# First layer of an image kernel: when an image's statistics are taken and its last blocks loaded

## The chip, the cores and the metric

The kernel runs on one core of a Trainium2 chip. The metric is device time in microseconds (us) for one execution of the whole program. Before the change three runs gave 17787.79, 17788.97 and 17808.69 us, a median of 17788.97.

## The reference

The input is a batch of 8 images of 64 channels and 192 by 192 pixels, in float32. Two layers follow one another. The diff touches the first alone, which is, for each image `x`:

```python
h = group_norm(x, gn1_w, gn1_b)            # needs mean and variance of the whole image, by group of 8 channels
xf = rfft2(h)                              # 2D transform; only 32 x 32 modes are kept
o  = two small complex layers on the modes, gelu between them
h  = irfft2(o) + h + x
residual = h
h  = group_norm(h, gn2_w, gn2_b)
feats = gelu(c1(h, fe_w, fe_b))            # c1 is a 1 x 1 convolution over the channels
shared = sum over 2 of gelu(c1(feats, shared_w)) / 2
gate   = top 4 of 16 experts, from the mean of feats over the image (a small network, softmax)
out    = shared + sum over the 4 chosen of gelu(c1(feats, expert_w)) * gate + residual
```

The second layer is a selective state space scan over all pixels of the batch as one sequence, with a convolution ahead of it and a layer norm behind it.

## The kernel before

The program is written with one instruction stream for each engine, and semaphores between them. `layer0` takes one image after the other, in hardware loops over the images. An image has two copies on the chip. `xh` holds rows for the transform, in 8 chunks of 8 channels (1152 KB, two DMAs each), in five buffers: two of their own (chunks 0, 1, 5, 6) and three that lie in `arena` (chunks 2, 3, 4, 7). `big` holds the whole image with channels on the partitions (64 channels times two halves of the image), in 9 blocks of 2048 columns (two DMAs of 512 KB each); these loads are called x0 to x8 here. `big` later takes the output too.

For one image the stages are:

- Row transform (L380): for each of 8 chunks TensorE makes two halves of 16 matmuls (32 records each in the trace), one in a PSUM bank that ScalarE copies out (L542) and one in a bank that VectorE copies out (L653). TensorE uses four banks in turn, so chunk i+2 needs the copies of chunk i.
- Column transform (L389): 32 pairs of matmuls. Behind the first quarter TensorE waits for the image's mean and variance (`mv_done`, set by the aggregate L667), behind the second for the next step of the group norm.
- Statistics (L639): 48 `bn_stats` instructions on VectorE, one for 384 columns of `big`, then one aggregate (L667).
- Mixing of the modes (L405, L406, L416), column inverse (L431), row inverse (L441) with VectorE adding the result to `big` (L702), second group norm, `feats` (L464, L577).
- Convolutions: 108 uses, each of 4 matmuls (L512), a gelu on ScalarE (L599) and an accumulation into `big` on VectorE (L780). Uses 0 to 35 are the shared ones, the rest those of the experts. They go in six groups of three pixel pairs, all four experts for a group before the next group.

Before the change the 48 statistics of an image are taken in two places. The first 18 (`STAT_EARLY`) need x0 to x3 (`X_FIRST`), counted by the semaphore `x_loaded[0]`, and stand in the convolutions of the image before it, one behind each use from use 84 (`STAT_AT`) on. The first image's stand ahead of the loop. The other 30 stand between the copies L653 of the row transform: those that x0 to x3 suffice for behind copies 0 and 1, the rest behind copies 2 to 7, after one wait for x4 to x8 (`x_loaded[1]`). The last image has its own copy of VectorE's code, without early statistics.

All DMAs of the layer are issued by SP on one queue, in the order written in `image` under `@block.sync` (L316 to L345): rows 5, 6 and 7 of the image, each when its buffer is free; next image's rows 0 and 1; then for each group of pairs the stores of `big` to `u_dram` (L331), six DMAs of 256 KB, with rows 2, 3 or 4 of the next image where a store frees their part of `arena`, then a wait until the group before it is stored, and the loads of those blocks of `big` that are then free. By that rule x0 goes out after group 1, x1 and x2 after group 2, x3 after group 3, x4 and x5 after group 4, x6 after group 5. Behind the last group a wait for its stores follows, and x7 and x8 go out, ahead of the rows 5 of the next image.

Of the kernel before, what the change touches and what calls it, by code (L numbers as in the profile page):

```python
# [24 lines left out]
PAD = 3  # L25
# [81 lines left out]
DVE_GATE_AT = {"attend": 9, "spread": 13, "rank": 16, "weigh": 19, "normalise": 23, "pick": 27}  # L107
XLOAD = 2048
N_XLOAD = COLS // XLOAD
X_FIRST = 4  # L110
STAT_EARLY = 18
STAT_AT = 84
STAT_FIRST = X_FIRST * XLOAD // ROW2
ROWS_AT = 8192
ROW_BUFS = 5
# [2 lines left out]
def layer0(nc, semaphores, d, x, u_dram):  # L118
# [6 lines left out]
    with ExitStack() as ctx:  # L125
# [3 lines left out]
        def sem(name):  # L129
            return semaphores.enter_context(nc.semaphore("f_" + name))  # L130
# [98 lines left out]
        x_loaded = [sem(f"x_loaded{i}") for i in range(2)]  # L229
        X_LOADS = (X_FIRST, N_XLOAD - X_FIRST)  # L230
        u_stored = [sem(f"u_stored{i}") for i in range(2)]
        pad_stored = sem("pad_stored")
        a1_ready, a1_act, a1_dve = sem("a1_ready"), sem("a1_act"), sem("a1_dve")
        a2_ready, a2_p, a2_q = sem("a2_ready"), sem("a2_p"), sem("a2_q")
        gdve = sem("gdve")
# [35 lines left out]
        def _(sp):  # L271
# [30 lines left out]
            def load_rows(b, i):  # L302

                for hh in range(2):
                    sp.dma_start(xh[i % ROW_BUFS][:, hh, :, :],
                                 x[bass.ds(b, 1), i * CHC:(i + 1) * CHC, hh * HALF:(hh + 1) * HALF, :]
                                 .rearrange("b c p w -> p (b c) w")).then_inc(xh_loaded[i % ROW_BUFS], 16)
# [8 lines left out]
            def image(b, last):  # L316
                for i in range(ROW_BUFS, N_CHC):
                    sp.wait_ge(a1_ready, b * (2 * N_CHC) + 2 * (i - ROW_BUFS + 1))
                    load_rows(b, i)
                if not last:  # L320
                    sp.wait_ge(a1_ready, b * (2 * N_CHC) + 2 * (ROW_BUFS + 1))
                    load_rows(b + 1, 0)
                    sp.wait_ge(conv_done, b * TOP_K + TOP_K)
                    load_rows(b + 1, 1)
                loaded = 0
                for g in range(PAIRS // ROUND):
                    for k in range(ROUND):
                        p = g * ROUND + k
                        wait_summed(sp, b, max(u for u in range(USES) if USE[u][0] == p))
                        for hh in range(2):  # L330
                            sp.dma_start(u_dram[:, bass.ds(b * (2 * COLS) + (PAD + hh * COLS + p * 2 * PIX), 2 * PIX)],  # L331
                                         big[hh * IMG_C:(hh + 1) * IMG_C, p * 2 * PIX:(p + 1) * 2 * PIX]).then_inc(u_stored[g % 2], 16)
                        if not last and p in rows_free:
                            load_rows(b + 1, rows_free[p])
                    if not last and g > 0:
                        sp.wait_ge(u_stored[(g - 1) % 2], b * (PAIRS * 16) + (g - 1) // 2 * (ROUND * 32) + ROUND * 32)
                        while (loaded + 1) * XLOAD <= g * ROUND * 2 * PIX:
                            load_x(b + 1, loaded)
                            loaded += 1
                if not last:  # L340
                    sp.wait_ge(u_stored[1], b * (PAIRS * 16) + PAIRS * 16)
                    while loaded < N_XLOAD:
                        load_x(b + 1, loaded)
                        loaded += 1

            sp.wait_ge(w_ready, 1)
            sp.dma_start(u_dram[:, 0:PAD], st[0:IMG_C, 0, 0:PAD]).then_inc(pad_stored, 16)
            for i in range(ROW_BUFS):
                load_rows(0, i)
            for i in range(N_XLOAD):  # L350
                load_x(0, i)
            with sp.Fori(0, B - 1) as b:
                image(b, False)
            image(B - 1, True)
            for i in range(2):
                sp.wait_ge(u_stored[i], PAIRS * 16 * B)
            sp.wait_ge(pad_stored, 16)

        @block.tensor
        def _(pe):  # L360
# [248 lines left out]
        def _(dve):  # L609
# [28 lines left out]
            def statistics(i):  # L638
                dve.bn_stats(st[:, i, :], big[:, i * ROW2:(i + 1) * ROW2]).then_inc(bn_done, 1)  # L639

            def image(b, last):
                own = [0]

                def step(ins):
# [2 lines left out]
                    ins.then_inc(gdve, 1)  # L647
                    dve.wait_ge(gdve, b * STEPS + own[0])

                done = STAT_EARLY  # L650
                for i in range(N_CHC):
                    dve.wait_ge(a1_ready, b * (2 * N_CHC) + 2 * i + 2)
                    dve.tensor_copy(y_w[:, 1, :, :, i * CHC:(i + 1) * CHC].rearrange("p y r c -> p c r y"),  # L653
                                    ps[2 * (i % 2) + 1][0:HALF, :].rearrange("p (c r y) -> p c r y", c=CHC, r=2)).then_inc(a1_dve, 1)
                    if i == 2:
                        dve.wait_ge(x_loaded[1], b * (32 * X_LOADS[1]) + 32 * X_LOADS[1])

                    upto = STAT_EARLY + (STAT_FIRST - STAT_EARLY) * (i + 1) // 2 if i < 2 else \
                        STAT_FIRST + (N_ROW2 - STAT_FIRST) * (i - 1) // (N_CHC - 2)
                    while done < upto:  # L660
                        statistics(done)
                        done += 1

                dve.wait_ge(bn_done, b * N_ROW2 + N_ROW2)
                own[0] += 1
# [103 lines left out]
                    dve.tensor_reduce(conv_b[:, SHARED:CONVS], prod_b[:, :, :], AX.X, ALU.add).then_inc(pick_done, 1)  # L769

                gate_step = {"attend": attend, "spread": spread, "rank": rank, "weigh": weigh, "normalise": normalise, "pick": choose}
                done = 0
                for use, (p, e) in enumerate(USE):
                    dve.wait_ge(g_done, b * USES + use + 1)
                    before = [u for u in range(use) if USE[u][0] == p]
                    if before:
                        wait_summed(dve, b, before[-1])
                    at = 2 * (use % SLOTS)
                    h = big[:, 2 * p * PIX:2 * (p + 1) * PIX]
                    dve.scalar_tensor_tensor(h, ps_all[:, at:at + 2, :].rearrange("p t x -> p (t x)"),  # L780
                                             1 / SHARED if e < SHARED else gate[:, e - SHARED:e - SHARED + 1],
                                             h, ALU.mult, ALU.add).then_inc(acc_done, 1)
                    for name, at in DVE_GATE_AT.items():
                        if at == use:
                            gate_step[name]()
                            assert name != "pick" or own[0] == STEPS, own[0]
                    if not last and use >= STAT_AT:
                        if done == 0:
                            dve.wait_ge(x_loaded[0], b * (32 * X_LOADS[0]) + 64 * X_LOADS[0])
                        if done < STAT_EARLY:  # L790
                            statistics(done)
                            done += 1
                assert last or done == STAT_EARLY, done

            dve.wait_ge(x_loaded[0], 32 * X_LOADS[0])
            for i in range(STAT_EARLY):
                statistics(i)
            with dve.Fori(0, B - 1) as b:
                image(b, False)
            image(B - 1, True)  # L800

        @block.gpsimd
        def _(pool):
# [729 lines left out]
```

## Time and profile before

One execution was profiled. It took 17798.74 us, its span from the first to the last instruction is 17797.0 us, and 1.7 us lie around the span.

| | before |
|---|---|
| median of the runs | 17788.97 us |
| profiled execution | 17798.74 us |
| its span | 17797.0 us |
| mean granted TensorE clock | 0.943 |
| TensorE busy | 15385.0 us (86%) |
| VectorE busy | 16325.8 us (92%) |
| ScalarE busy | 11495.0 us (65%) |
| GpSimd busy | 14901.1 us (84%) |
| DMA | 3743.82 MB, mean 210 GB/s |

The page divides the span into 40 equal slices. GpSimd is idle in the first six and busy in the rest, which are the second layer's; the first layer takes roughly the first sixth of the span. Engines are PE (TensorE matmuls), PEld (TensorE weight loads), DVE (VectorE), ACT (ScalarE), POOL (GpSimd) and SP, which issues the DMAs. The granted clock is given as a share: 1.00 is 2.4 GHz and 0.50 is 1.2 GHz.

### The profile page before, as it was taken

How to read it: one execution, taken by the hardware profiler on the slowest of the kernel's cores; microseconds unless marked ns; L12 is line 12 of the kernel's file. 1: busy time of each engine (PE TensorE's matmuls, PEld its weight loads, DVE VectorE, ACT ScalarE, POOL GpSimd, SP SyncE). 2: the span in 40 equal slices, each digit the busy share in tenths (PEclk: the TensorE clock that was granted, in tenths of full speed). 3: DMA queues.
4: the chain of work that ended last, by engine and by line, in shares of the span. 5: the costliest groups of instructions: out<-in, count | busy, mean ns of one | idle time of the engine just before them, and what ended most of it. 6: DMA issues, size and time to landing. Idle time of an engine off the chain costs nothing. (4 is left out here: it accounts for less than half of the span.)

```text
span 17797.0 us, 270849 instructions
## 1 busy us (share of the span) xinstructions
PE 15385.0 (86%) x77068; PEld 5387.7 (30%) x77068; DVE 16325.8 (92%) x10849; ACT 11495.0 (65%) x12325; POOL 14901.1 (84%) x6820
## 2 busy tenths in 40 slices
PE   7888787888888888888888888888888888888888
PEld 4554453222222222222222222222222222222222
DVE  5556656999999999999999999999999999999999
ACT  4466556666666666666666666666666666666666
POOL 0000002999999999999999999999999999999999
PEclk9888888999999999999999999999999999999999
DMA  3322332777777777777777777777777777777776
GB/s 88 90 65 66 96 94 78 236 238 239 238 238 239 237 238 237 239 238 236 240 238 236 240 237 238 241 237 238 238 238 239 236 239 239 236 240 238 238 240 219
DMA packets 1188450, 3743.82 MB, mean 210 GB/s; under 512 B 156768, under 2 KB 257232, under 8 KB 1178960
## 3 DMA queue, kind: packets, MB, share of 16 engines
q1 hardware_dynamic: 1188176, 3740.25, 65.9%
q8 instruction: 162, 2.65, 0.1%
q14 instruction: 112, 0.92, 0.0%
HBM read 3550.89 MB, written 188.74 MB: 210 GB/s over the span
## 5 line engine op out<-in xcount | busy, mean ns | idle before, releaser
L1405 POOL TENSOR_TENSOR m_hc<-m_h,m_hc 128x1024 f32<-128x1024 f32 x4608 | 10821.0, 2401 | 12.4 <-DVE m_h L1385 10.8
L1385 DVE TENSOR_TENSOR_SCAN m_h<-m_decay,m_h,m_slots 128x1024 f32<-128x1024 f32 x3168 | 7262.8, 2329 | 0.1
L1120 PE MATMUL m_y_ps<-m_hc,m_ident 64*64 64x512 f32 x36864 | 4691.6, 625 | 2.1 <-POOL m_hc L1405 2.1
L1322 ACT ACTIVATE m_decay<-m_delta,m_a_neg 128x1024 f32<-128x1024 f32 x3168 | 3500.5, 1140 | 627.1 <-DVE m_h L1385 591.2
L1369 DVE TENSOR_TENSOR m_slots<-m_du,m_slots 128x1024 f32<-128x1024 f32 x3168 | 3740.4, 1213 | 158.3 <-PE m_slots L1112 154.0
L1414 POOL TENSOR_TENSOR m_bsb<-m_du,m_bsb 128x1024 f32<-128x1024 f32 x1440 | 3484.8, 2420 | 162.6 <-DVE m_du L1396 162.1
L1112 PE MATMUL m_slots<-m_parts,m_sel 96*128 96x512 bf16 x6336 | 2074.2, 412 | 1521.7 <-DVE m_h L1385 1480.1
L1385 DVE TENSOR_TENSOR_SCAN m_h<-m_slots,m_h,m_bsb 128x1024 f32<-128x1024 f32 x1440 | 3343.8, 2322 | 0.0
L1317 ACT ACTIVATE m_slots<-m_delta,m_a_neg 128x1024 f32<-128x1024 f32 x1440 | 1607.4, 1116 | 2562.0 <-DVE m_h L1385 2562.0
L819 POOL TENSOR_TENSOR f_xh<-f_exp_w,f_pick 128x1024 f32<-128x1024 f32 x32 | 60.9, 1904 | 2691.9 <-DVE f_conv_b L769 2690.0
L1120 PEld LDWEIGHTS m_y_ps<-m_hc,m_ident 64*64 64x64 f32 x36864 | 1203.2, 135 | 2587.4 <-issue 2587.3
L1112 PEld LDWEIGHTS m_slots<-m_parts,m_sel 96*128 96x128 bf16 x6336 | 388.8, 98 | 4231.7 <-DVE m_h L1385 3599.8
L512 PE MATMUL f_ps<-f_arena,f_conv_w 64*64 64x512 f32 x6912 | 987.5, 650 | 336.3 <-DVE f_big L780 239.1
L599 ACT ACTIVATE f_ps<-f_ps,f_conv_b 128x1024 f32<-128x1024 f32 x864 | 931.7, 1088 | 391.2 <-PE f_ps L512 362.4
L1263 ACT ACTIVATE m_delta<-m_proj 128x1024 f32<-128x1024 f32 x288 | 295.0, 1024 | 805.6 <-PE m_proj L1165 805.6
L780 DVE SCALAR_TENSOR_TENSOR f_big<-f_ps,f_gate,f_big 128x1024 f32<-128x1024 f32 x576 | 710.9, 1276 | 52.0 <-ACT f_ps L599 47.6
L1222 ACT ACT_TABLE_LOAD x581 | 745.4, 1283 | 14.9 <-DVE m_w_skip L1361 4.6
L1139 PE MATMUL m_proj<-m_u,m_w_convA 128*128 128x512 f32 x1152 | 649.1, 645 | 119.5 <-DVE m_du L1396 103.2
L1161 PE MATMUL m_proj<-m_e_plus,m_ident 128*128 128x512 f32 x1152 | 685.1, 680 | 7.0 <-ACT m_e_plus L1259 7.0
L1242 ACT ACTIVATE m_e_abs<-m_proj,m_dt_b 128x1024 f32<-128x1024 f32 x288 | 321.0, 1115 | 526.6 <-PE m_proj L1155 526.6
L1162 PE MATMUL m_proj<-m_e_abs,m_ident 128*128 128x512 f32 x1152 | 624.8, 625 | 0.0
L1164 PE MATMUL m_proj<-m_du,m_ident 128*128 128x512 f32 x1152 | 624.0, 625 | 0.0
(229 smaller groups left out, 17318.0 us busy)
## 6 DMA issues: line engine op xcount, KB each, us to landing
m_hc<-c_scratch SPq DMA_DIRECT2D x4608, 512.0 KB, 5.8
m_bsb<-b_scratch SPq DMA_DIRECT2D x1440, 512.0 KB, 4.7
m_u<-u_scratch SPq DMA_DIRECT2D x288, 256.8 KB, 4.0
m_u<-u_scratch SPq DMA_DIRECT2D x288, 256.5 KB, 3.6
f_big<-in_x_dram SPq DMA_DIRECT2D x144, 512.0 KB, 9.6
u_scratch<-f_big SPq DMA_DIRECT2D x288, 256.0 KB, 3.8
m_ures<-u_scratch SPq DMA_DIRECT2D x576, 128.0 KB, 4.5
out_dram<-m_ost SPq DMA_DIRECT2D x576, 128.0 KB, 2.3
```

The lines of the kernel that those rows point to most:

```text
L512: mm = pe.matmul(ps[2 * (use % SLOTS) + t][hh * IMG_C:(hh + 1) * IMG_C, :], conv_w[rows, e, rows], feats[rows, (2 * p + hh) * PIX:(2 * p + ...
L599: act.activation(v, v, ACT.Gelu, bias=conv_b[:, e:e + 1]).then_inc(g_done, 1)
L780: dve.scalar_tensor_tensor(h, ps_all[:, at:at + 2, :].rearrange("p t x -> p (t x)"), 1 / SHARED if e < SHARED else gate[:, e - SHARED:e - ...
L1112: mm = pe.matmul(slots[:, n % 2, j * TOK:(j + 1) * TOK], sel[:, j * NS + n, :], parts[q][:, :], start=True, stop=True)
L1120: mm = pe.matmul(y_ps[j * C:(j + 1) * C, r, :], ident[r * C:(r + 1) * C, r * C:(r + 1) * C], hc[r * C:(r + 1) * C, n % RING, j * TOK:(j + ...
L1222: act.preload_act_table_set(name)
L1317: act.activation(slots[:, n % 2, :], delta[q][:, :, :].rearrange("p j t -> p (j t)"), ACT.Exp, scale=a_neg[:, n:n + 1]).then_inc(expy_done, 1)
L1322: act.activation(decay[:, n % A_RING, :], delta[q][:, :, :].rearrange("p j t -> p (j t)"), ACT.Exp, scale=a_neg[:, n:n + 1]).then_inc(exp_ ...
L1369: dve.tensor_tensor(slots[:, n % 2, :], du[q][:, :, :].rearrange("p j t -> p (j t)"), slots[:, n % 2, :], ALU.mult).then_inc(dbu_done, 1)
L1385: dve.tensor_tensor_scan(h[:, n, :], a, b, h[:, n, MAC - 1:MAC], ALU.mult, ALU.add).then_inc(scan_done, 1)
L1405: pool.tensor_tensor(hc[:, n % RING, :], h[:, n, :], hc[:, n % RING, :], ALU.mult).then_inc(hc_done, 1)
L1414: pool.tensor_tensor(b, du[q][:, :, :].rearrange("p j t -> p (j t)"), b, ALU.mult).then_inc(dbuy_done, 1)
```

## The change

All 48 statistics of an image are taken in its own transform. VectorE waits for x0 to x6 ahead of the first copy (`X_FIRST` is 7 now), takes up to 7 statistics behind each copy until the 37 that x0 to x6 suffice for are done, waits for x7 and x8 behind the last copy, and takes the remaining 11. The early statistics in the convolutions and ahead of the loop are gone, and VectorE runs one loop over all 8 images.

SP issues x7 and x8 of an image among its rows 5, 6 and 7: rows 5, a wait for the last group's stores of the image before, x7, rows 6, x8, rows 7. They no longer stand at the end of the image before. For the first image x0 to x6 go out ahead of the loop. The store of the three padding columns counts on `u_stored[1]`, and the counts that others wait for grow by 16.

```diff
-X_FIRST = 4
-STAT_EARLY = 18
-STAT_AT = 84
+X_FIRST = 7
+X_LATE = N_XLOAD - X_FIRST
...
                 for i in range(ROW_BUFS, N_CHC):
                     sp.wait_ge(a1_ready, b * (2 * N_CHC) + 2 * (i - ROW_BUFS + 1))
                     load_rows(b, i)
+                    if i == ROW_BUFS:
+                        sp.wait_ge(u_stored[1], b * (PAIRS * 16) + 16)
+                    if i - ROW_BUFS < X_LATE:
+                        load_x(b, X_FIRST + i - ROW_BUFS)
...
                 if not last:
-                    sp.wait_ge(u_stored[1], b * (PAIRS * 16) + PAIRS * 16)
-                    while loaded < N_XLOAD:
-                        load_x(b + 1, loaded)
-                        loaded += 1
+                    assert loaded == X_FIRST, loaded
...
-            sp.dma_start(u_dram[:, 0:PAD], st[0:IMG_C, 0, 0:PAD]).then_inc(pad_stored, 16)
+            sp.dma_start(u_dram[:, 0:PAD], st[0:IMG_C, 0, 0:PAD]).then_inc(u_stored[1], 16)
             for i in range(ROW_BUFS):
                 load_rows(0, i)
-            for i in range(N_XLOAD):
+            sp.wait_ge(u_stored[1], 16)
+            for i in range(X_FIRST):
                 load_x(0, i)
...
-                done = STAT_EARLY
+                done = 0
+                dve.wait_ge(x_loaded[0], b * (32 * X_LOADS[0]) + 32 * X_LOADS[0])
                 for i in range(N_CHC):
                     dve.wait_ge(a1_ready, b * (2 * N_CHC) + 2 * i + 2)
                     dve.tensor_copy(y_w[:, 1, :, :, i * CHC:(i + 1) * CHC].rearrange("p y r c -> p c r y"),
                                     ps[2 * (i % 2) + 1][0:HALF, :].rearrange("p (c r y) -> p c r y", c=CHC, r=2)).then_inc(a1_dve, 1)
-                    if i == 2:
-                        dve.wait_ge(x_loaded[1], b * (32 * X_LOADS[1]) + 32 * X_LOADS[1])
-
-                    upto = STAT_EARLY + (STAT_FIRST - STAT_EARLY) * (i + 1) // 2 if i < 2 else \
-                        STAT_FIRST + (N_ROW2 - STAT_FIRST) * (i - 1) // (N_CHC - 2)
-                    while done < upto:
+                    while done < min(STAT_FIRST, (i + 1) * 7):
                         statistics(done)
                         done += 1
+                dve.wait_ge(x_loaded[1], b * (32 * X_LOADS[1]) + 32 * X_LOADS[1])
+                while done < N_ROW2:
+                    statistics(done)
+                    done += 1
...
-                    if not last and use >= STAT_AT:
-                        if done == 0:
-                            dve.wait_ge(x_loaded[0], b * (32 * X_LOADS[0]) + 64 * X_LOADS[0])
-                        if done < STAT_EARLY:
-                            statistics(done)
-                            done += 1
...
-            dve.wait_ge(x_loaded[0], 32 * X_LOADS[0])
-            for i in range(STAT_EARLY):
-                statistics(i)
-            with dve.Fori(0, B - 1) as b:
-                image(b, False)
-            image(B - 1, True)
+
+            with dve.Fori(0, B) as b:
+                image(b)
```

## Rows read from the trace of the kernel before

**Rows 1.** The page, part 1: busy time, share of the span and instructions.

```profile
PE 15385.0 (86%) x77068; PEld 5387.7 (30%) x77068; DVE 16325.8 (92%) x10849; ACT 11495.0 (65%) x12325; POOL 14901.1 (84%) x6820
```

**Rows 2.** Groups, 0 to 2800 us: instruction | busy, mean ns | idle before <-releasers.

```profile
L639 DVE BATCH_NORM_STATS2 f_st<-f_big 128x6 f32<-128x384 f32 x384 | 192.6, 542 | 225.1 <-DMA f_big<-in_x_dram 225.1
```

**Rows 3.** VectorE's timeline, convolutions: start, length, instruction [idle before <-releaser].

```profile
410.49 0.56 DVE L639 BATCH_NORM_STATS2 f_st<-f_big 128x6 f32<-128x384 f32 x1 [14.78 <-DMA f_big<-in_x_dram]
...
439.08 7.35 DVE L780 SCALAR_TENSOR_TENSOR f_big<-f_ps,f_gate,f_big 128x1024 f32<-128x1024 f32 x6
...
720.63 33.27 DVE L780 SCALAR_TENSOR_TENSOR f_big<-f_ps,f_gate,f_big 128x1024 f32<-128x1024 f32 x27 [0.16 <-ACT f_ps L599]
```

**Rows 4.** VectorE's timeline, the transform of image 1.

```profile
471.81 1.94 DVE L639 BATCH_NORM_STATS2 f_st<-f_big 128x6 f32<-128x384 f32 x4 [10.11 <-DMA f_big<-in_x_dram]
...
508.95 2.36 DVE L639 BATCH_NORM_STATS2 f_st<-f_big 128x6 f32<-128x384 f32 x5
511.36 1.45 DVE L667 BATCH_NORM_AGGREGATE f_mv<-f_st 128x2 f32<-128x288 f32 x1
```

**Rows 5.** TensorE's timeline, the transform of image 1.

```profile
444.10 11.09 PE L380 MATMUL f_ps<-f_dft_h,f_xh 96*96 96x64 f32 x128
...
477.07 20.74 PE L380 MATMUL f_ps<-f_dft_h,f_xh 96*96 96x64 f32 x128 [5.56 <-DMA f_xh<-in_x_dram]
497.60 10.45 PE L380 MATMUL f_ps<-f_dft_h,f_arena 96*96 96x64 f32 x64
509.24 7.06 PE L389 MATMUL f_ps<-f_dft_w,f_arena 96*128 96x64 f32 x32 [1.19 <-DVE f_arena L653]
516.10 0.53 PE L396 MATMUL f_ps<-f_mv,f_group_avg 128*128 128x1 f32 x2
```

**Rows 6.** Busy time by stretch: length, engines; then granted clock, DMA share, GB/s.

```profile
455.00:460.00 5.00, 5.00 (x62) 5.00 (x61) 1.88 (x3) 1.04 (x1) 0.00 (x0) 1.00 1.07 291
...
465.00:470.00 5.00, 5.00 (x62) 5.00 (x60) 0.00 (x0) 1.04 (x1) 0.00 (x0) 1.00 1.01 224
...
475.00:480.00 5.00, 2.93 (x18) 2.93 (x19) 4.56 (x10) 0.00 (x0) 0.00 (x0) 0.50 1.11 240
```

**Rows 7.** SP's timeline: x4 and x5, then x6.

```profile
432.23 2.62 SPq L312 DMA_DIRECT2D f_big<-in_x_dram  x4
...
450.82 1.49 SPq L312 DMA_DIRECT2D f_big<-in_x_dram  x2
```

**Rows 8.** DMA issues at 434.5:434.7 and 451.6:452: count, size, us to landing.

```profile
f_big<-in_x_dram SPq DMA_DIRECT2D x1, 512.0 KB, 14.1
...
f_big<-in_x_dram SPq DMA_DIRECT2D x1, 512.0 KB, 11.3
```

**Rows 9.** VectorE's timeline, the transform of the first image.

```profile
79.18 8.38 DVE L639 BATCH_NORM_STATS2 f_st<-f_big 128x6 f32<-128x384 f32 x18 [43.32 <-DMA f_big<-in_x_dram]
87.47 0.99 DVE L653 COPY f_arena<-f_ps 96x512 f32<-96x512 f32 x1
...
101.32 1.94 DVE L639 BATCH_NORM_STATS2 f_st<-f_big 128x6 f32<-128x384 f32 x4 [6.35 <-DMA f_big<-in_x_dram]
```

**Rows 10.** TensorE's timeline, the transform of the first image.

```profile
88.52 25.86 PE L380 MATMUL f_ps<-f_dft_h,f_arena 96*96 96x64 f32 x160 [22.58 <-DVE f_arena L653]
...
134.65 10.45 PE L380 MATMUL f_ps<-f_dft_h,f_arena 96*96 96x64 f32 x64
```

**Rows 11.** TensorE's timeline, the column inverse in images 0, 1 and 7.

```profile
189.81 18.82 PE L431 MATMUL f_ps<-f_idft_h,f_arena 64*128 64x192 f32 x64 [1.34 <-DVE f_arena L689]
...
557.01 8.03 PE L431 MATMUL f_ps<-f_idft_h,f_arena 64*128 64x192 f32 x48 [0.25 <-DVE f_arena L696]
...
2705.20 18.69 PE L431 MATMUL f_ps<-f_idft_h,f_arena 64*128 64x192 f32 x64 [1.38 <-DVE f_arena L689]
```

**Rows 12.** Busy time by stretch in the column inverse, images 0 and 1.

```profile
192.50:195.00 2.50, 2.50 (x9) 2.10 (x8) 2.50 (x5) 2.50 (x5) 0.00 (x0) 0.50 0.00 0
...
557.50:560.00 2.50, 2.50 (x17) 2.47 (x16) 2.50 (x6) 2.50 (x5) 0.00 (x0) 1.00 0.00 0
```

More of the change, by code:

```diff
@@ L231, in layer0 @@
         u_stored = [sem(f"u_stored{i}") for i in range(2)]
-        pad_stored = sem("pad_stored")
         a1_ready, a1_act, a1_dve = sem("a1_ready"), sem("a1_act"), sem("a1_dve")
@@ L335, in image @@
                     if not last and g > 0:
-                        sp.wait_ge(u_stored[(g - 1) % 2], b * (PAIRS * 16) + (g - 1) // 2 * (ROUND * 32) + ROUND * 32)
+                        sp.wait_ge(u_stored[(g - 1) % 2], b * (PAIRS * 16) + (g - 1) // 2 * (ROUND * 32) + ROUND * 32 + (g - 1) % 2 * 16)
                         while (loaded + 1) * XLOAD <= g * ROUND * 2 * PIX:
@@ L355, in _ @@
             for i in range(2):
-                sp.wait_ge(u_stored[i], PAIRS * 16 * B)
-            sp.wait_ge(pad_stored, 16)
+                sp.wait_ge(u_stored[i], PAIRS * 16 * B + i * 16)
         @block.tensor
@@ L639, in statistics, with image @@
                 dve.bn_stats(st[:, i, :], big[:, i * ROW2:(i + 1) * ROW2]).then_inc(bn_done, 1)
-            def image(b, last):
+            def image(b):
                 own = [0]
@@ L771, in image @@
                 gate_step = {"attend": attend, "spread": spread, "rank": rank, "weigh": weigh, "normalise": normalise, "pick": choose}
-                done = 0
                 for use, (p, e) in enumerate(USE):
@@ L786, in image @@
                             assert name != "pick" or own[0] == STEPS, own[0]
-                    if not last and use >= STAT_AT:
-                        if done == 0:
-                            dve.wait_ge(x_loaded[0], b * (32 * X_LOADS[0]) + 64 * X_LOADS[0])
-                        if done < STAT_EARLY:
-                            statistics(done)
-                            done += 1
-                assert last or done == STAT_EARLY, done
-            dve.wait_ge(x_loaded[0], 32 * X_LOADS[0])
-            for i in range(STAT_EARLY):
-                statistics(i)
-            with dve.Fori(0, B - 1) as b:
-                image(b, False)
-            image(B - 1, True)
+            with dve.Fori(0, B) as b:
+                image(b)
         @block.gpsimd
```

## The prediction

> **What bounds the kernel now.** I read the page's engine totals first [rows 1], then the grouped view of the first layer's stretch [rows 2], then the timelines of VectorE, TensorE and the DMA issues around one image boundary. VectorE is busy for 92% of the span, but that is the second layer, which the diff doesn't touch. In the first layer the statistics line L639 has 384 instructions (48 for each of 8 images) and 225.1 us of idle time ahead of them, all put down to loads of `big` [rows 2].
>
> Both waits of a boundary stand in [rows 3, 4]. Near the end of image 0's convolutions VectorE stands still for 14.78 us until 410.49, waiting for the next image's loads x0 to x3 (load i fills block i of `big`); then it runs 18 statistics between 17 accumulations, and 6 accumulations follow, to 446.43. In the transform it waits again until 471.81, when x8 has landed. TensorE starts the row transform at 444.10, stands still for 5.56 us ahead of chunk 5 for its rows, and goes on at 477.07 [rows 5]. This is where the larger price lies: before the stall a chunk (64 records) takes 11.09/128*64 = 5.5 us, after it 20.74/128*64 = 10.4 us. The granted clock is 1.00 at 465 to 470 and 0.50 at 475 to 480 [rows 6]: the second of the two levels, 1.2 instead of 2.4 GHz. It doesn't come back while L380 and L389 run, though TensorE is then fully busy.
>
> **The change part by part.**
>
> *Convolutions.* The wait and the 18 statistics leave each of the 7 boundaries. Accumulations alone follow each other every 33.27/27 = 1.23 us [rows 3]. From 410.49 - 14.78 = 395.71 there remain 17 + 6 = 23, so they end at 395.7 + 23*1.23 = 424.0 instead of 446.4: 22.4 us earlier. TensorE keeps up at that pace in the same row.
>
> *What is late next.* VectorE's first copy of the transform now stands behind a wait for x0 to x6. Behind it on VectorE stand all copies of the transform, and TensorE waits for the copy of chunk 0 before the second half of chunk 2. So x6's landing sets the stage. x3 lands at 410.49 as before, since what precedes it is unchanged. Then one SP queue must move the stores, rows and x loads of two groups: 6 stores of 256 KB, 2 row halves of 576 KB and 4 x halves for x4 and x5, then 6 stores, 2 row halves and 2 x halves for x6. The last half of x5 was issued at about 434.4 and took 14.1, that of x6 at about 451.5 and took 11.3 [rows 7, 8]: the second set took 462.8 - 448.5 = 14.3 us with the queue always full. x7 and x8 took (471.8 - 462.8)/2 = 4.5 each, so the first set takes 14.3 + 4.5 = 18.8. With the convolutions 22.4 us shorter the queue has no pause left: x6 lands at 410.5 + 18.8 + 14.3 = 443.6, nearly 20 us after the convolutions end. Bounds by bytes: the sets hold 8.65 MB; at the best rate of these stretches (291 GB/s) they end at 440.2, at the slowest (224) at 449.1 [rows 6]. I take 443.6, which comes from the same transfers.
>
> *The transform.* TensorE starts about 22.4 earlier too, at 421.7. Two and a half chunks at full clock take 13.9, to 435.6, and then it waits until copy 0 is done, 443.6 + 0.1 + 1.0 (a copy, [rows 9]) = 444.7: a stall of 9 us, longer than the one after which the clock was at 0.50. I therefore put the remaining 352 records at half clock. The first image shows just this sequence now: copy 0 late, then 352 records from 88.52 to 134.65 + 10.45 = 145.10, 56.6 us [rows 10]. L380 ends at 444.7 + 56.6 = 501.3 instead of 497.60 + 10.45 = 508.05: **6.7 us per boundary**. Of 22.4 won in the convolutions some 16 go back, because the clock falls three chunks earlier and the wait is longer. With the bounds of x6 it is 10.2 and 1.3.
>
> *Row loads and x7, x8.* SP now sends rows 5 as soon as chunk 0 is done, then waits for the last stores, then x7, rows 6, x8, rows 7 (the last behind chunk 2). From 443.6 at 4.5 per x load and 5 per row chunk, rows 5 are there at 449, x8 at 463, rows 7 at 468. Chunk 5 begins at 444.7 + 2.5*10.4 = 470.7 and chunk 7 at 491: the 5.56 us go without a successor. The new wait on SP holds rows 6 for the last stores, with 20 us to spare.
>
> *Statistics at the tail.* After copies 0 to 5 stand 7, 7, 7, 7, 7 and 2 statistics, at most 7*0.47 + 1.0 = 4.3 us beside a chunk of 10.4. After copy 7 stand 11 instead of 5: 11*0.47 = 5.2 plus 1.45 for the aggregate, from 508.95 on the old clock to 515.6; TensorE needs the mean at 516.10, behind a quarter of L389 at half clock [rows 4, 5]. Covered, by half a microsecond; without the cover (full clock, 7.06 halved) it would cost 3 us. I take 0, at most 0.3 each.
>
> *First image.* Now 18 statistics start at 79.18, with x3, and copy 0 follows at 87.47. x8 is there at 101.32, so a load takes 4.4, x6 lands at 92.5 and copy 0 is done at 93.5 instead of 88.5 [rows 9, 10]: **+5**. The folded pad store and the unpeeled last image move nothing on the path; I take 0.
>
> Sum: 7*6.7 - 5 = 42 less, against 17798.7 of the profiled execution (span 17797.0 and 1.7 around it): 17756.8. That execution is 9.7 above the median of the runs, so on the median it is 17789 - 42 = 17747. The bounds of x6 give 7*10.2 - 5 = 66 less and 7*1.3 - 5 = 4 less.
>
> *A place that can go either way.* The column inverse L431 (64 records) takes 18.82 and 18.69 in the first and last image; in image 1 (and alike in 2 to 6) 48 of the records take 8.03, the 64 about 11 [rows 11]. In the first image the granted clock is at 0.50 from 192.5 on, in image 1 at 1.00 [rows 12], after the same L389 and L405. So where the clock falls depends on timing that the change shifts. One such fall costs 18.7 - 11 = 7.8 us. I take the number as unchanged, two of eight; none or all eight is possible, -16 to +47.
>
> *A rule weighed.* After the stall the rows show TensorE fully busy at 0.50 for 31 us of L380 and on through L389. The Trainium skill, "TensorE: Matmul & The Clock Gate", section "The HAM clock gate (the "warmup" mystery)", says that throttled is the default state and sustained matmul activity releases it. By that rule the clock would come back soon after the new stall; by the rows it doesn't under L380, and the trace disagrees with the rule here. The sum goes by the rows, and the rule's outcome is the third rival.
>
> **The rivals.**
> 1. *The clock falls in L431 in the six images that now escape it* (the other side). Price 6*7.8 = 47: 17747 + 47 = 17794, slower than before; it decides from the sixth additional image on (42/7.8 = 5.4). For it: two of eight do it now without any change in their work. Against: the other six repeat one pattern, and a new pattern need not be the bad one. 18%.
> 2. *The queue is the bound at its slower rate*: x6 at 449.1, nothing won: 17789 - 4 = 17785; below 220 GB/s it turns into a loss. For it: 224 GB/s under x loads at 465 [rows 6]. Against: that same stretch is already in my 4.5. 13%.
> 3. *The clock comes back, or doesn't fall, in the transform.* 352 records at 86.6 ns take 30.5 instead of 56.6, and L389 saves half of its 28 us less the 3 us at the tail: some 37 per boundary, 17747 - 7*37 = 17488. Against it speaks every transform record after a stall [rows 5, 10]. 3%.
> 4. *The queue runs at 291 GB/s*: 17789 - 66 = 17723. 10%.
>
> **How the numbers follow.** Forecast 56%, with its own range 17722 to 17772 (x6 a microsecond either way, and two falls in L431 more or less). What a measurement can tell from no change is 0.2%, 35.6 us: faster means under 17753.4, close to my number. Faster: 0.32 of the forecast, rivals 3 and 4: 0.45. Same: 0.24 of the forecast, half of rival 1 and most of rival 2: 0.43. Slower: the other half of rival 1, with more lost behind L431 than its own length, and the tail of rival 2: 0.12. The range 17700 to 17805 takes in the bounds of x6 and rival 1's price; outside it are rival 3 and the ends of the others.
>
> **What would show it.** VectorE: no wait at L639 in the convolutions, accumulations every 1.23 us to their end, a wait of nearly 20 us ahead of the first L653, and 11 statistics ahead of L667. TensorE: about 9 us idle inside the third chunk and none ahead of chunk 5, then records of 161 ns. From the end of the last use to L667 more time than now, from one L667 to the next 6 to 7 us less than now. The forecast is wrong if x6 lands before TensorE needs copy 0, if the granted clock is 1.00 in L389, or if L431 takes 18.7 us in most images.

## The result, and the profile after

The kernel after takes 17760.51 us (median of 14 runs) beside 17790.16 us for the kernel before (14 runs in the same sessions): a ratio of 0.9981 with a 95% interval of 0.9973 to 0.9989, which is 29.7 us less, from 20 to 48. The forecast was 42 less. The profiled execution took 17750.6 us with a span of 17748.8; the span of before was 17797.0.

In the kernel after, lines stand one to three earlier in the code: the row transform is L379, the column transform L388, the matmul of the means L395, the column inverse L430, the statistics L638, the aggregate L666 and the accumulation L778.

The page's totals, which answer [rows 1]:

```profile
PE 15450.5 (87%) x77068; PEld 5490.4 (31%) x77068; DVE 16349.1 (92%) x10849; ACT 11482.8 (65%) x12325; POOL 14912.4 (84%) x6820
```

TensorE is busy for 65 us longer and the kernel is shorter all the same. A busy time that grows with the same instructions points to a lower clock, and that is the first thing to look for. The grouped view of 0 to 2800 us answers [rows 2]:

```profile
L638 DVE BATCH_NORM_STATS2 f_st<-f_big 128x6 f32<-128x384 f32 x384 | 180.2, 537 | 0.0
...
L653 DVE COPY f_arena<-f_ps 96x512 f32<-96x512 f32 x64 | 65.0, 1016 | 473.0 <-PE f_ps L379 273.7 <-DMA f_big<-in_x_dram 199.3
...
L379 PE MATMUL f_ps<-f_dft_h,f_arena 96*96 96x64 f32 x2048 | 330.7, 366 | 48.8 <-DVE f_arena L653 48.8
L379 PE MATMUL f_ps<-f_dft_h,f_xh 96*96 96x64 f32 x2048 | 286.7, 332 | 52.5 <-DMA f_xh<-in_x_dram 40.9 <-issue 11.5
```

The statistics wait for nothing any more (225.1 us before). The wait has gone to the copies, 199.3 us for the image's loads. The row transform's 4096 records took 264.4 + 230.2 = 494.6 us before and take 617.4 now. And the row of "issue" has grown to 11.5 us, from 0.4 before: time in which TensorE waited for nothing that the profile shows.

VectorE's timeline around the first boundary answers [rows 3, 4]:

```profile
382.45 40.97 DVE L778 SCALAR_TENSOR_TENSOR f_big<-f_ps,f_gate,f_big 128x1024 f32<-128x1024 f32 x33
442.60 1.01 DVE L653 COPY f_arena<-f_ps 96x512 f32<-96x512 f32 x1 [19.18 <-DMA f_big<-in_x_dram]
...
501.15 5.12 DVE L638 BATCH_NORM_STATS2 f_st<-f_big 128x6 f32<-128x384 f32 x11
506.32 1.45 DVE L666 BATCH_NORM_AGGREGATE f_mv<-f_st 128x2 f32<-128x288 f32 x1
```

The accumulations end at 423.4, then VectorE stands still for 19 us until load x6 is there. From one aggregate to the next the five whole periods between images 1 and 6 took 358.0 to 358.8 us before and take 350.3 to 352.6 now: 6.8 less on the mean. TensorE's timeline of the same boundary answers [rows 5]:

```profile
420.97 5.91 PE L379 MATMUL f_ps<-f_dft_h,f_xh 96*96 96x64 f32 x67
428.46 8.28 PE L379 MATMUL f_ps<-f_dft_h,f_xh 96*96 96x64 f32 x61 [1.59 <-issue]
436.54 5.33 PE L379 MATMUL f_ps<-f_dft_h,f_arena 96*96 96x64 f32 x32
443.67 25.86 PE L379 MATMUL f_ps<-f_dft_h,f_arena 96*96 96x64 f32 x160 [1.81 <-DVE f_arena L653]
469.32 20.69 PE L379 MATMUL f_ps<-f_dft_h,f_xh 96*96 96x64 f32 x128
489.80 10.45 PE L379 MATMUL f_ps<-f_dft_h,f_arena 96*96 96x64 f32 x64
501.44 7.06 PE L388 MATMUL f_ps<-f_dft_w,f_arena 96*128 96x64 f32 x32 [1.19 <-DVE f_arena L653]
508.30 0.53 PE L395 MATMUL f_ps<-f_mv,f_group_avg 128*128 128x1 f32 x2
```

The wait for copy 0 is 1.81 us, not 9, because the records ahead of it are already slow. The busy times by stretch say when that began (length, engines, then granted clock, DMA share, GB/s), and answer [rows 6]:

```profile
425.00:430.00 5.00, 3.41 (x41) 3.27 (x40) 0.00 (x0) 0.00 (x0) 0.00 (x0) 1.00 1.00 305
430.00:435.00 5.00, 5.00 (x37) 5.00 (x36) 0.00 (x0) 3.18 (x3) 0.00 (x0) 0.55 1.11 252
435.00:440.00 5.00, 5.00 (x33) 5.00 (x33) 0.00 (x0) 0.00 (x0) 0.00 (x0) 0.50 1.05 295
```

The clock falls soon after 430, two microseconds behind the gap of 1.59 us at record 67 and eleven ahead of the wait for copy 0. Full DMA engines alone are not what lowers it: the first stretch of [rows 6] has a DMA share of 1.07 at a clock of 1.00. So it goes in six of the seven boundaries, with gaps of 1.3 to 2.2 us. In image 4 the gap is 0.51 us, and there the transform runs as the prediction had it:

```profile
1475.65 5.91 PE L379 MATMUL f_ps<-f_dft_h,f_xh 96*96 96x64 f32 x67
1482.06 5.40 PE L379 MATMUL f_ps<-f_dft_h,f_xh 96*96 96x64 f32 x61 [0.51 <-issue]
1487.29 2.88 PE L379 MATMUL f_ps<-f_dft_h,f_arena 96*96 96x64 f32 x32
1499.65 25.86 PE L379 MATMUL f_ps<-f_dft_h,f_arena 96*96 96x64 f32 x160 [9.47 <-DVE f_arena L653]
```

```profile
1485.00:1490.00 5.00, 5.00 (x61) 5.00 (x60) 0.00 (x0) 2.17 (x3) 0.00 (x0) 1.00 1.11 261
1490.00:1495.00 5.00, 0.18 (x3) 0.04 (x1) 0.00 (x0) 1.02 (x1) 0.00 (x0) 0.70 1.03 227
```

Two and a half chunks at full clock, 9.47 us of waiting, and the clock falls in the wait. The period of image 4 is no shorter or longer than the others (352.60 us to its aggregate, 350.28 from it): work at half clock ahead of copy 0 fills the time that would otherwise be waited, and from copy 0 on both go at half clock.

### The profile page after: what moved, and what is told of

Same layout as the page of the kernel before. It is cut to its first block, busy times and chain, and to the rows that moved or that the text cites. A ratio compares the mean times of both kernels' runs of the same rounds, so it can differ in the third digit from the quotient of the medians.

```text
span 17748.8 us, 271088 instructions
## 1 busy us (share of the span) xinstructions
PE 15450.5 (87%) x77068; PEld 5490.4 (31%) x77068; DVE 16349.1 (92%) x10849; ACT 11482.8 (65%) x12325; POOL 14912.4 (84%) x6820
## 4 chain that ended last, share of the span: by engine, by line
POOL 25%; issue 24%; DMA 11%; DVE 11%; PE 6%; ACT 3%; SPq 3%; POOLq 0%; DVEq 0%; ACTq 0%
POOL m_hc L1392 15%; DMA m_hc<-c_scratch 11%; DVE m_h L1372 9%; POOL m_bsb L1401 8%; ACT m_slots L1304 1%; PE m_slots L1099 1%; POOL m_ost L1411 1%; SPq L1073 1%; DVE m_slots L1356 1%; PE m_proj L1148 1%; POOL m_pc L1406 1%; PE m_y_ps L1107 1%; PE m_proj L1149 1%; PE m_proj L1151 1%; PE m_proj L1152 1%
## 5 line engine op out<-in xcount | busy, mean ns | idle before, releaser
L1392 POOL TENSOR_TENSOR m_hc<-m_h,m_hc 128x1024 f32<-128x1024 f32 x4608 | 11138.7, 2586 | 9.3 <-DVE m_h L1372 9.2
L1107 PE MATMUL m_y_ps<-m_hc,m_ident 64*64 64x512 f32 x36864 | 4644.4, 618 | 97.7 <-POOL m_hc L1392 88.9
L1401 POOL TENSOR_TENSOR m_bsb<-m_du,m_bsb 128x1024 f32<-128x1024 f32 x1440 | 3763.3, 2613 | 163.6 <-DVE m_du L1383 162.2
L778 DVE SCALAR_TENSOR_TENSOR f_big<-f_ps,f_gate,f_big 128x1024 f32<-128x1024 f32 x576 | 706.8, 1279 | 52.8 <-ACT f_ps L598 46.5
L1148 PE MATMUL m_proj<-m_e_plus,m_ident 128*128 128x512 f32 x1152 | 741.7, 732 | 7.0 <-ACT m_e_plus L1246 7.0
L1142 PE MATMUL m_proj<-m_xc,m_w_dt 128*128 128x512 f32 x1152 | 599.8, 602 | 0.0
```

What stands on the lines that cost most here:

```text
L1107: mm = pe.matmul(y_ps[j * C:(j + 1) * C, r, :], ident[r * C:(r + 1) * C, r * C:(r + 1) * C], hc[r * C:(r + 1) * C, n % RING, j * TOK:(j + ...
L1148: pe.matmul(proj[:, j, :], ident[:, :], e_plus[:, j, :], start=True, stop=False)
L1392: pool.tensor_tensor(hc[:, n % RING, :], h[:, n, :], hc[:, n % RING, :], ALU.mult).then_inc(hc_done, 1)
L1401: pool.tensor_tensor(b, du[q][:, :, :].rearrange("p j t -> p (j t)"), b, ALU.mult).then_inc(dbuy_done, 1)
```

## The experiments

Two questions stood open. What makes the clock fall in the row transform, and is it the clock or the image's last loads that a boundary pays for? Theory A: the wait for x6, ahead of copy 0, makes it fall, as the prediction had it. Theory B: any gap does, also the short one at record 67, which comes from the full DMA queue. Rival C: the gain comes from the loads' new order and not from the statistics.

**The wait for x0 to x6 behind copy 2** (`wait_late`). Copies 0 to 2 don't wait for the image any more.

```diff
-                dve.wait_ge(x_loaded[0], ...)            # ahead of copy 0
...
+                    if i == 2:
+                        dve.wait_ge(x_loaded[0], ...)    # behind copy 2
-                    while done < min(STAT_FIRST, (i + 1) * 7):
+                    while i >= 2 and done < min(STAT_FIRST, (i - 1) * 8):
```

> The changed kernel, but VectorE's wait for x0 to x6 stands behind copy 2 of the row transform instead of ahead of copy 0 (statistics in steps of 8 from copy 2 on); all transfers as they are. Theory A: the clock falls in the transform because TensorE waits for copy 0, which waits for x6. Then it stays at 1.00 here, the row transform ends some 30 us and the column transform some 44 us earlier at each of 7 boundaries: about 17760 - 20 (first image, which no longer waits for x6 at copy 0) - 7*40 = 17460. Theory B: the clock falls already some 8 us into the transform, from the gap of 1.3 to 2.2 us behind record 67 that the trace puts down to issue, and x6 costs only what TensorE still waits at record 160, 0.5 to 2.4 us. Then 17760 - 20 - 7*2 = 17726, and the granted clock is 0.50 from chunk 1 on.

Measured: 17719.47 us, a ratio of 0.9961 [0.9947, 0.9974], near the 17726 of theory B. That is 41 us below the kernel after, not 300, and in the two profiles 24 of it come from the first image, whose mixing starts at 160.16 instead of 184.15. TensorE's timeline, and two stretches:

```profile
406.35 5.91 PE L379 MATMUL f_ps<-f_dft_h,f_xh 96*96 96x64 f32 x67
413.57 8.21 PE L379 MATMUL f_ps<-f_dft_h,f_xh 96*96 96x64 f32 x61 [1.32 <-issue]
421.57 30.93 PE L379 MATMUL f_ps<-f_dft_h,f_arena 96*96 96x64 f32 x192
```

```profile
410.00:415.00 5.00, 3.68 (x44) 3.55 (x42) 0.00 (x0) 0.00 (x0) 0.00 (x0) 1.00 1.00 320
415.00:420.00 5.00, 5.00 (x38) 5.00 (x37) 1.03 (x1) 3.17 (x3) 0.00 (x0) 0.57 1.11 262
```

No copy is waited for, and the clock falls at the same place behind the same short gap. Theory A falls: taking the wait away gives back the wait alone.

**The statistics alone** (`stats_only`): the kernel after, with x7 and x8 loaded at the end of the image before, as the kernel before has them.

```diff
-                    if i - ROW_BUFS < X_LATE:
-                        load_x(b, X_FIRST + i - ROW_BUFS)
...
+                    while loaded < N_XLOAD:
+                        load_x(b + 1, loaded)
```

> The statistics as in the changed kernel, but x7 and x8 go out at the end of the image before, ahead of rows 5, as in the kernel before. Theory A, B: rows 5 land some 9 us later, near 457, and chunk 5 begins at half clock near 470, so nothing moves: 17760, within 10. Rival C: taking x7 and x8 out of the way of rows 5 carries a good part of the gain; then TensorE waits for rows ahead of chunk 5 again and the time is 17775 to 17790.

Measured: 17747.19 us, a ratio of 0.9977 [0.9968, 0.9986], the kernel after's within the intervals, though 13 us under its median where at most 10 were expected. Its trace has the gap at record 67 in all seven boundaries (1.33 to 2.15 us), and the clock falls there each time. **The loads alone** (`loads_only`) is the other half: the kernel before with x7 and x8 between the row loads.

```diff
+                    if i - ROW_BUFS < 2:
+                        load_x(b, N_XLOAD - 2 + i - ROW_BUFS)
...
-                    while loaded < N_XLOAD:
-                        load_x(b + 1, loaded)
```

> The kernel before with only the load order changed: x7 behind rows 5 and x8 behind rows 6; 18 early statistics in the convolutions and the wait for x8 behind copy 2 stay. Theory A, B: the 14.8 us wait and the 18 statistics stay in the convolutions; x8 lands two row chunks later, near 481 instead of 472, and copy 3 stands behind it, so TensorE waits for VectorE until 482 where it waited for rows until 477: 5 more per boundary, about 17790 + 35 = 17825. Rival C: rows 5 land 9 us earlier, the stall and with it the half clock are gone or shorter: 17760 or below.

Measured: 17836.18 us, a ratio of 1.0027 [1.0017, 1.0037], 46 us slower than before. VectorE and TensorE:

```profile
486.56 1.94 DVE L639 BATCH_NORM_STATS2 f_st<-f_big 128x6 f32<-128x384 f32 x4 [23.80 <-DMA f_big<-in_x_dram]
```

```profile
489.46 15.62 PE L380 MATMUL f_ps<-f_dft_h,f_xh 96*96 96x64 f32 x96 [14.19 <-DVE f_arena L653]
```

x8 comes later between the row loads, and the copies behind the wait for it hold TensorE for 14.19 us. Rival C falls: the gain is the statistics' move, and the loads' new order by itself costs time. In the profiled execution the clock falls in the column inverse in seven of eight images (two before); with 17881.04 us it is the slowest of nine, so the count need not hold for the others.

**The kernel after once more** (`after_again`), a second profile with no edit, to see what varies by itself.

> The changed kernel once more, for a second profile. In the first pair of profiles the first layer ended 59.5 us earlier and the second layer took 11.4 us longer. If the second layer's time varies by itself, it lies anywhere between 14840 and 14860 here, and L430 is at half clock in some images; if the change lengthens it, it is again 14850 or more, and L430 takes 11.1 us in all images.

Measured: 17761.72 us. The first layer ends at 2917.4 (2895.1 in the first profile, 2954.6 in before), the second layer takes 14842.6 us (14853.8 and 14842.4). The column inverse runs at half clock in images 0 and 7, as in before; in the first profile of after it does in none:

```profile
196.94 18.78 PE L430 MATMUL f_ps<-f_idft_h,f_arena 64*128 64x192 f32 x64 [1.37 <-DVE f_arena L688]
```

The same 64 records took 2.86 + 8.03 us there, with 0.25 between them. So up to two falls at 8.4 us each, and 11 us of the second layer, come and go with no change to the code.

**Three loads of the image behind rows 5 to 7** (`late_x`): only x0 to x3 are loaded during the convolutions, so the queue is not full when the transform starts; x4 and x5 go behind rows 5, x6 behind rows 6, x7 and x8 behind rows 7. VectorE waits for x0 to x3 behind copy 1, for x4 to x6 behind copy 4 and for x7 and x8 behind copy 7; the wait ahead of copy 0 is gone. Here and in the kernels below the row transform is L380, the column transform L389 and the first mixing matmul L405; the expectations call the last two L387 and L403.

```diff
-X_FIRST = 7
+X_FIRST = 4
+X_MID = 3
...
-                    if i - ROW_BUFS < X_LATE:
-                        load_x(b, X_FIRST + i - ROW_BUFS)
+                    for j in ((4, 5), (6,), (7, 8))[i - ROW_BUFS]:
+                        load_x(b, j)
...
+                    if i in (1, 4):
+                        dve.wait_ge(x_loaded[i // 4], ...)
-                    while done < min(STAT_FIRST, (i + 1) * 7):
+                    while done < (0, 7, 14, 21, 29, 37, 37, 37)[i]:
```

> The changed kernel with a shorter queue where the row transform starts: only x0 to x3 go out during the convolutions; x4 and x5 go out behind rows 5, x6 behind rows 6, x7 and x8 behind rows 7. No copy waits for loads before copy 5 (waits behind copies 1, 4 and 7; 7, 14, 21, 29, 37 statistics done behind copies 1 to 5, 11 at the end). The same bytes, matmuls and statistics. Theory B (TensorE waits behind record 67 for its own instructions because their fetch stands behind a full DMA queue, and that gap lets the clock fall): the gap there is under 0.5 us, the granted clock 1.00 through the row transform, which takes 45 us instead of 79; then some 5 us of wait for the mean behind the first quarter of L387 and half clock again. That is 31 us per boundary and 20 in the first image: 17760 - 237 = 17523. Theory D (the gap belongs to the place in the code, whatever the queue): gap of 1.3 to 2.2 us, half clock from there, 77 us for the row transform as with the late wait: about 17720.

Measured: 17578.91 us, a ratio of 0.988 [0.9864, 0.9897], nearer to theory B. TensorE's timeline, and two stretches:

```profile
391.72 11.09 PE L380 MATMUL f_ps<-f_dft_h,f_xh 96*96 96x64 f32 x128
402.65 16.48 PE L380 MATMUL f_ps<-f_dft_h,f_arena 96*96 96x64 f32 x192
418.97 5.60 PE L380 MATMUL f_ps<-f_dft_h,f_xh 96*96 96x64 f32 x64
428.12 10.12 PE L380 MATMUL f_ps<-f_dft_h,f_xh 96*96 96x64 f32 x64 [3.55 <-DMA f_xh<-in_x_dram]
```

```profile
425.00:430.00 5.00, 1.88 (x14) 1.88 (x15) 0.00 (x0) 0.00 (x0) 0.00 (x0) 0.86 1.03 212
430.00:435.00 5.00, 5.00 (x34) 5.00 (x33) 2.00 (x5) 1.06 (x1) 0.00 (x0) 0.50 1.10 203
```

The gap at record 67 is gone, though the place in the code is the same, so theory D falls. Six chunks run at full clock, and the clock falls at the next gap, 3.55 us in which TensorE waits for rows 6, now queued behind x4 and x5. The miss against the 17523 that theory B gave is mainly this new wait and the half clock behind it, 58.2 us of row transform instead of 45: theory B had named the rule and not the next gap.

**The same with the two small matmuls of mean and variance later** (`late_x_mv`): from the 8th and 16th row of the column transform to the 24th and its end.

```diff
-                    if ky == 7:
+                    if ky == 23:
...
-                    if ky == 15:
+                    if ky == 31:
```

> As late_x, with TensorE's two waits for the mean and the variance behind the third quarter and the end of the column transform instead of its first and second quarter. Theory B: the clock stays at 1.00 through both transforms, L387 takes 14 instead of 28 us, and the first mixing matmul L403 starts some 70 us after the row transform instead of 110: 17760 - 20 - 7*40 = 17460. Theory D: half clock as before, and the chain from the mean to the scale now ends some 5 us behind the column transform instead of under it: about 17720 + 8*5 = 17760.

Measured: 17607.25 us, a ratio of 0.9901 [0.9884, 0.9917], 28 slower than `late_x` and far from the 17460 of theory B, which had taken both transforms at full clock:

```profile
481.91 0.53 PE L399 MATMUL f_ps<-f_gm,f_group_avg 128*128 128x1 f32 x2
487.18 2.05 PE L405 MATMUL f_ps<-f_arena,f_mix_p 128*128 128x512 f32 x2 [4.74 <-ACT f_arena L551]
```

With the column transform still at half clock nothing waited for the mean where it stood, and now the chain from the variance to the mixing lies bare behind it, 4.74 us. The move is right only where the mean is what TensorE waits for.

**All of x4 to x8 behind rows 7** (`rows_first`), so that no row load queues behind an image load, with VectorE's waits for x4 to x8 behind the last copy; and **the same with the small matmuls later** (`rows_first_mv`).

```diff
-                    if i == ROW_BUFS:
-                        sp.wait_ge(u_stored[1], b * 384 + 16)
-                    for j in ((4, 5), (6,), (7, 8))[i - ROW_BUFS]:
-                        load_x(b, j)
+                sp.wait_ge(u_stored[1], b * 384 + 16)
+                for j in range(X_FIRST, N_XLOAD):
+                    load_x(b, j)
...
-                    while done < (0, 7, 14, 21, 29, 37, 37, 37)[i]:
+                    while done < (0, 5, 10, 15, 21, 21, 21, 21)[i]:
```

> late_x with the image's last loads (4 to 8) all issued behind row loads 5, 6 and 7, so that no row load queues behind an image load. In late_x TensorE waited 3.4 to 5.9 us for rows 6 at the start of the seventh chunk of the row transform, and from there the clock was at half. Theory B (the clock falls at the first gap of more than a microsecond or two in the row transform, whatever its cause): without a wait for rows the transform stays at full clock and takes about 45 us instead of 58, so it ends near 437 in the first boundary instead of 449.9. The image's last load still lands near 447, its 11 statistics and the aggregate end near 453.5, and the matmul of the means, behind eight rows of the column transform, waits for them some 13 us, after which the column transform runs at half clock as before: mixing starts 2 to 4 us sooner per image, 14 to 30 us in all, about 17557. Rival E (the queue alone sets the boundary, the clock of the row transform nothing): mixing starts when it did, 17579, and the transform may even be at half clock by another wait.

> rows_first with the two small matmuls of mean and variance moved from the 8th and 16th row of the column transform to the 24th and its end. Theory B: row transform at full clock to about 437, the column transform behind it at full clock too (14 us), so that the first small matmul is reached near 449 and waits 4 to 5 us for the aggregate at 453.5 instead of 13; mixing starts near 460 instead of 480.5 in late_x, about 20 us sooner in each of seven images: 17440. If the clock falls in that last wait, a quarter of the column transform costs 3.5 us more per image: 17465. Rival E: the boundary is set by the image's last load and by the chain of the mean behind it, which late_x had hidden under a slow column transform: mixing starts no sooner than 475, 17540 or more.

Measured: 17544.85 us, a ratio of 0.9859 [0.9842, 0.9877], and 17477.46 us, a ratio of 0.9821 [0.9803, 0.9838]: **1.8% below the kernel before**, and the best of all. TensorE's timeline of `rows_first` at the column transform, then the whole of `rows_first_mv`, and its clock:

```profile
442.30 4.63 PE L389 MATMUL f_ps<-f_dft_w,f_arena 96*128 96x64 f32 x32 [1.19 <-DVE f_arena L653]
457.19 0.59 PE L396 MATMUL f_ps<-f_mv,f_group_avg 128*128 128x1 f32 x2 [10.26 <-DVE f_mv L669]
```

```profile
394.43 11.09 PE L380 MATMUL f_ps<-f_dft_h,f_xh 96*96 96x64 f32 x128
405.36 16.48 PE L380 MATMUL f_ps<-f_dft_h,f_arena 96*96 96x64 f32 x192
421.68 11.04 PE L380 MATMUL f_ps<-f_dft_h,f_xh 96*96 96x64 f32 x128
432.56 5.60 PE L380 MATMUL f_ps<-f_dft_h,f_arena 96*96 96x64 f32 x64
439.36 18.34 PE L389 MATMUL f_ps<-f_dft_w,f_arena 96*128 96x64 f32 x96 [1.19 <-DVE f_arena L653]
457.49 0.53 PE L396 MATMUL f_ps<-f_mv,f_group_avg 128*128 128x1 f32 x2
470.02 2.05 PE L405 MATMUL f_ps<-f_arena,f_mix_p 128*128 128x512 f32 x2 [4.74 <-ACT f_arena L551]
```

```profile
435.00:440.00 5.00, 3.81 (x44) 3.70 (x43) 1.19 (x2) 2.33 (x2) 0.00 (x0) 1.00 1.01 229
440.00:445.00 5.00, 5.00 (x34) 5.00 (x33) 5.00 (x12) 0.00 (x0) 0.00 (x0) 0.70 1.02 232
```

The row transform runs through at full clock: 512 records in 43.7 us instead of the 79.3 of the kernel after. The clock now falls 1.8 to 2.6 us behind the last gap left, the 1.19 us between the row and the column transform, in all seven boundaries of `rows_first_mv`. No run closes this gap, so it is not shown that the gap lowers the clock there and not the column transform's own records. The column transform was expected at full clock and is not, and the 4.74 us behind the variance stood in neither sum, so that mixing starts at 470.0 and not near 460. The time lies between the 17465 given for a fall of the clock in the last wait and rival E's 17540. Taking 14 us off the row transform gives `rows_first` about 5 per image against `late_x`, since the mean behind the image's last load becomes the wait (10.26 us); moving that wait gives the rest.

## Why the prediction was right or wrong

*The convolutions*: right. Accumulations alone end at 423.4 (424.0 predicted), and no wait is left in them.

*What is late next*: right. Copy 0 starts at 442.60, behind 19.18 us of waiting; 443.6 and nearly 20 were predicted. The queue with no pause moved the two sets of transfers at the pace they had before.

*The transform*: right in its end, 500.3 against 501.3, and **wrong in the step that leads there**. "A stall of 9 us, longer than the one after which the clock was at 0.50" took the cause from the only gap that the trace of before shows at that price. The stall measures 0.5 to 2.4 us in six boundaries (9.47 in image 4 alone), and the clock has fallen 11 to 16 us earlier, at a gap at record 67 that the prediction did not have at all. The trace of before holds this gap once, short, in image 3:

```profile
1166.53 5.40 PE L380 MATMUL f_ps<-f_dft_h,f_xh 96*96 96x64 f32 x61 [0.37 <-issue]
```

The end came out right because copy 0 waits for x6 either way and 352 records at half clock follow. So it says nothing for the cause: image 4, where the long stall came as predicted, has no other period than the rest. Nor are [rows 10] the sequence that the prediction took them for. The first image's records are slow from its first one on, 20.71/128 = 0.16 us each, ahead of its stall as well as behind it:

```profile
40.10 20.71 PE L380 MATMUL f_ps<-f_dft_h,f_xh 96*96 96x64 f32 x128 [40.10 <-DMA f_xh<-in_x_dram]
```

They give the price of 352 records at half clock, and no fall. The price of the missing step shows in the experiments: whoever had followed the prediction's cause would have moved the wait for x6 and won 41 us (`wait_late`). Starting the transform with no image load under way, and without that wait, won 182 (`late_x` against the kernel after), some 31 of them in the first image, and taking away the next two waits as well won 283 (`rows_first_mv`).

Where the gap comes from can be read, though no run isolates it. The trace's DMA records hold a 16 KB instruction load on queue 8 that begins at or just after the start of each transform from image 1 on. The table gives the time from the transform's first record to it and the gap at record 67, and ahead of these how many halves of image loads are issued and not landed when the transform starts, and the DMA share in the 5 us or so before. It is the first boundary of each kernel where no image is named:

| kernel | image halves under way | DMA share ahead | start to instruction load, us | gap at record 67, us |
|---|---|---|---|---|
| `rows_first_mv` | 0 | 0.49 | 0.04 | none |
| `late_x` | 0 | 0.54 | 0.07 | none |
| before | 2 | 1.05 | 2.51 | none |
| `loads_only` | 2 | 1.04 | 3.09 | none |
| before, image 3 | 2 | 1.02 | 3.44 | 0.37 |
| after, image 4 | 4 | 1.08 | 3.73 | 0.51 |
| `wait_late` | 4 | 1.08 | 4.69 | 1.32 |
| after | 4 | 1.10 | 4.88 | 1.59 |

The later the load, the longer the gap. So it is in the 70 boundaries of the ten profiles: no gap in the 40 where the load begins up to 3.1 us after the start, 0.10 to 0.51 us in the three where it begins at 3.26 to 3.73, and 1.06 to 2.15 us in the 27 where it begins at 4.28 or later. In all 30 with a gap, TensorE takes up its next record 1.2 to 1.6 us after this load has ended; the 67 records ahead of it take 5.91. The clock falls there in all 27, and in none of the three.

What tells the kernel after from before is not that the DMA engines are full, which they are in both, but how much is still on its way. In before two halves of image loads land after the transform has started, the last 3.4 to 4.6 us into it; in after it is four, the last 6.9 to 8.7 us into it, and the instruction load comes some 2 us later. This would be why a transform that starts in the middle of the image's loads has the gap. It remains an inference from the order of the numbers: no kernel here moved the instruction load alone.

*Row loads, and the statistics at the tail*: right. No wait for rows is left, and the aggregate ends at 507.8, half a microsecond ahead of L395 at 508.30.

*First image*: the mechanism right, the term mis-sized. Copy 0 starts at 95.90, and TensorE goes on at

```profile
96.96 25.86 PE L379 MATMUL f_ps<-f_dft_h,f_arena 96*96 96x64 f32 x160 [30.22 <-DVE f_arena L653]
```

That is 8.4 us later than in [rows 10], where 5 was predicted. In this execution the first image's x halves came every 2.38 us instead of 2.28, and the row halves ahead of them every 2.50 instead of 2.33. In the second profile of after the loss was 6.9.

*The rule weighed*: the sum rightly went by the rows. The clock is at half from 430.5 on, through 57 us of L379 after copy 0 and all of L388, and comes back only in the mixing. The section "The HAM clock gate (the "warmup" mystery)" of "TensorE: Matmul & The Clock Gate" in the Trainium skill has sustained activity release the throttle; here, too, the trace disagrees with it for these two lines.

*The column inverse*, taken as unchanged at two of eight: none and two in the two profiles of after, and between none and seven in the kernels here. Over the ten profiles, 80 inverses, it ran at half clock where it started 14.09 to 14.44 us after the mixing did (22 times), at full clock where it started 14.53 to 15.76 after (56 times), and at 14.46 once so and once so. What sets that distance within a kernel stays open, and so does the count of falls that an execution gets.

*The sum.* In the profiled pair the first layer ends 59.5 us earlier: +8.4 in the first image, -49.5 in seven boundaries (7.1 each, where 6.7 was predicted), -16.9 for two falls that this execution did not have, -1.5 at the end. The second layer gives 11.4 back. Without the falls the first layer has -42.6, and the -42 that was forecast; the second profile, with both falls, has -37.2. The 12 us between the forecast and the median of 14 runs are within its interval, and as large as what the second layer varies by itself.

The rivals: the clock did not stay or come back (0.50 in L388), the queue was neither at its slower nor at its faster rate (copy 0, which waits for x6, starts at 442.60; the bounds for x6 were 440.2 and 449.1), and falls in nearly every column inverse, seven of eight, came in `loads_only` alone.

## What to carry to other kernels

A stall after which the clock is low need not be the one that lowered it: put the granted clock in narrow stretches beside every gap, down to a microsecond, and take the first. Where an engine's stage starts while the DMA engines are full, look for a gap with the releaser "issue" early in it, and count what is still on its way in the queue; loads that are not needed yet then cost more than their bytes. And a clock that holds pays only as far as the next wait: each gap taken away here showed the next one, and moving the mean's place cost 28 us where TensorE waited for no mean, and won 67 where it waited 10 us in each image for one.

## What the runs showed that was not expected

- With a gap of 1.06 to 2.15 us in the row transform the clock fell from 1.00 to 0.50, in 27 boundaries of 27; with one of 0.10 to 0.51 it did not, in three of three. In `wait_late` it then stayed at half for 102 us (415.7 to 518.1), with no wait longer than 1.19 us in between.
- A 16 KB instruction load begins 0.04 us after the stage's start with no image load under way and 4.88 us after it with four halves under way; in the timeline it shows as "issue" alone.
- In the column inverse the same 64 records take 11.1 or 18.8 us, and the stage behind them starts 8.4 us later, in some executions of the same kernel and not in others.
